# Gated bias sums as one stacked rounded product, a tanh for the tree router, an earlier router maximum

### Which function is being tuned?

```python
# L0_ffn: 8 experts, hidden 1024, the two largest gates kept
probs = softmax(xm @ Wg)
gates = probs where it is among the top 2, else 0
h = gelu(einsum('td,edh->teh', xm, W1) + b1)
y = einsum('teh,eho->teo', h, W2) + b2
out = einsum('te,teo->to', gates, y)

# L2_ffn: 8 experts, hidden 2048, the gates are the leaves of a binary tree of depth 3
for d in range(3):
    p = sigmoid(flat_x @ rw[off:off + n].T + rb[off:off + n])
    leaf = (leaf[:, :, None] * stack([1 - p, p], axis=2)).reshape(n_tok, 2 * n)
y = einsum('neh,ehd->ned', gelu(...w1, b1), w2) + b2
out = einsum('ned,ne->nd', y, leaf)

# L3_ffn: 8 experts, top 2 by logits, no biases, and a shared expert
topk_w = softmax(top_k(xf @ gate_w.T, 2))
```

### What was edited?

- The gates are written three times, 32 columns apart, into `gates3`, and turned as 72 rows. VectorE rounds them to fp32r and puts the rounding rest into the third group of rows. `b2` is loaded three times, and GpSimd, once the layer's first product is done, rounds it and puts the rest into the second group. The second bias is then one fp32r product of 72 rows in place of an fp32 product of 8 rows.
- That product and its addition to `X` move from step 3 to step 5, the transposed gates are read behind the split of step 3, and four more steps of each of these two pipelines stand outside the loop.
- The tree router's sigmoid becomes a tanh of half the logits; it runs behind the first activation, and a one-column Gelu ahead of the pipeline takes the first use of that function.
- The last router's maximum stands ahead of the split of its fourth chunk.
- Three more transpositions keep TensorE busy ahead of the second graph layer; the one-row opener of two banks lies in another buffer; GpSimd clears `b2` and `gates3` at the start.

```diff
-BRIDGE = {"l0g": 0, "l0f": 11, "l1g": 6, ...
+BRIDGE = {"l0g": 0, "l0f": 11, "l1g": 9, ...
+SEED_ROWS = 72
+SEED_AT = 5
...
     # GpSimd
+            pool.memset(b2[:], 0.0).then_inc(sm("b2_zero"), 1)
+            pool.memset(gates3[:], 0.0).then_inc(sm("gates3_zero"), 1)
+            def split_b2(loaded):
+                pool.wait_ge(sm(loaded), 48)
+                link(pool.tensor_copy(b2_hl[:], b2[:]))
+                rows = slice(32, 32 + E8)
+                pool.tensor_tensor(b2_hl[rows, :], b2[rows, :], b2_hl[rows, :].bitcast(F32), ALU.subtract).then_inc(
+                    sm("b2_split"), 1)
...
                 inv_std(tag)
+                if tag in ("l0f", "l2f"):
+                    pool.wait_ge(chunk_done, (G_L0F if tag == "l0f" else G_L2F) + 1)
+                    split_b2("b2_" + tag[:2])
     # ScalarE
-                    if s == 0 and (pipe.lead or pipe.routed == 0):
+                    if s == 0 and pipe is not L2F:
                         after0()
...
                         activate(s, it)
+                    if s == 0 and pipe is L2F:
+                        after0()
...
-                act.activation(row[:, 1, 0:7], row[:, 0, 0:7], ACT.Sigmoid).then_inc(sm("l2f_p"), 1)
+                act.activation(row[:, 4, 0:7], row[:, 0, 0:7], ACT.Tanh, scale=0.5).then_inc(sm("l2f_p"), 1)
...
             round_x("l2f", False)
+            act.activation(warm[:], mhalf[:], L2F.act)
+            plain_x("l2f", "xlo")
             round_chunk(G_L2F + 1 + AHEAD)
-            plain_x("l2f", "xlo")
     # TensorE
-                return pe.matmul(dst, gT[:], b2[0:E8, :], start=True, stop=True)
+                pe.wait_ge(sm("b2_split"), nth("seed", tag))
+                return pe.matmul(dst, gT3[:], b2_hl[:], start=True, stop=True)
...
-                    if s == 3 and seeded:
+                    if s == SEED_AT and it is None and seeded:
                         seed(pipe.tag, wt[0][:]).then_inc(sm("seed"), 1)
     # VectorE
+            def thrice(tag):
+                dve.wait_ge(sm("gates3_zero"), 1)
+                dve.tensor_copy(gates3[:, :, 0:E8], gates[:, 0:E8].unsqueeze(1).broadcast_to([P, 3, E8])).then_inc(
+                    sm("gates"), 1)
+            def split_gates(tag):
+                dve.wait_ge(sm("gT"), nth("gT", tag))
+                link(dve.tensor_copy(gT3[:], ms[0:SEED_ROWS, 0:P]))
+                low = slice(64, 64 + E8)
+                dve.tensor_tensor(gT3[low, :], ms[low, 0:P], gT3[low, :].bitcast(F32), ALU.subtract).then_inc(
+                    sm("gTs"), 1)
...
-                    if s == 3 and seeded:
-                        copy_gates(pipe.tag)
...
                     if s == 3 and seeded:
+                        split_gates(pipe.tag)
+                    if s == SEED_AT and it is None and seeded:
                         dve.wait_ge(sm("seed"), nth("seed", pipe.tag))
...
-                link(dve.tensor_scalar(q, p, -1.0, 1.0, ALU.mult, ALU.add))
+                link(dve.tensor_scalar(p, row[:, 4, 0:7], 0.5, 0.5, ALU.mult, ALU.add))
+                link(dve.tensor_scalar(q, row[:, 4, 0:7], -0.5, 0.5, ALU.mult, ALU.add))
...
             split_part(G_L3F + 2, 0, 4)
-            split_part(G_L3F + 3, 0, 4)
 
             def route_l3():
...
                 negative_max("l3f", E8)
+                split_part(G_L3F + 3, 0, 4)
```

More of the change, by code:

```diff
@@ L29 @@
 WIDE_SLOTS = 4
-BRIDGE = {"l0g": 0, "l0f": 11, "l1g": 6, "l1f": 35, "l2g": 20, "l2f": 23, "l3g": 11, "l3f": 3}
+BRIDGE = {"l0g": 0, "l0f": 11, "l1g": 9, "l1f": 35, "l2g": 20, "l2f": 23, "l3g": 11, "l3f": 3}
 BRIDGE_L3G_OUT = (15, 21)
 HOT_GROUP = 4
+SEED_ROWS = 72
+SEED_AT = 5
 HOTS_AHEAD = 5
@@ L81, in loops, with first_looped @@
     def loops(self):
[L82 to L87, removed]
+        return (self.n - 4) // 4 - (0 if self.lead else 1)
+    def first_looped(self):
+        return 4 if self.lead else 8
+L0F = Pipe("l0f", G_L0F, 16, 2, 0, 0, ACT.Gelu_apprx_tanh, biased=0, widened=0, rounded=2, routed=0)
+L2F = Pipe("l2f", G_L2F, 32, 4, 16, 8, ACT.Gelu, biased=16, widened=16 - WIDE_SLOTS, rounded=2, routed=0)
+L3F = Pipe("l3f", G_L3F, 18, 2, 16 + 32, 8 + 16, ACT.Silu, lead=2)
 COL_HALVES = [slice(0, D // 2), slice(D // 2, D)]
@@ L166, in gnn_ffn_kernel @@
         side = sb("side", [P, KC, 256])
-        b2 = sb("b2", [33, D])
+        b2 = sb("b2", [SEED_ROWS, D])
+        b2_hl = sb("b2_hl", [SEED_ROWS, D], F32R)
         brow = sb("brow", [65, D])
@@ L196, in gnn_ffn_kernel @@
         gT = sb("gT", [E8, P])
+        gates3 = sb("gates3", [P, 3, 32])
+        gT3 = sb("gT3", [SEED_ROWS, P], F32R)
         row = sb("row", [P, 8, E8])
@@ L204, in gnn_ffn_kernel @@
         sel_cols = sb("sel_cols", [P, E8])
-        opener = sb("opener", [1, D], mybir.dt.bfloat16)
+        opener = bias_hl[0:1, 0:D // 2].bitcast(mybir.dt.bfloat16)
         src_hot = raw[:, RAW_SLOTS - 2].rearrange("p c n -> p (c n)").rearrange("p (k n) -> p k n", n=P)
@@ L290, in early_loads @@
                 if g == 5:
-                    small(b2[0:E8, :], A["L0_ffn_b2"], "b2_l0")
+                    sp.wait_ge(sm("b2_zero"), 1)
+                    for top in (0, 32, 64):
+                        small(b2[top:top + E8, :], A["L0_ffn_b2"], "b2_l0")
                 if g == RAW_SLOTS - 2:
@@ L360, in _ @@
                       allow_small_or_imprecise_dtypes=True).then_inc(sm("consts"), 1)
-            pool.memset(opener[:], 0.0).then_inc(sm("opener"), 1)
+            pool.memset(b2[:], 0.0).then_inc(sm("b2_zero"), 1)
[6 more added lines that the diff above has]
+                    sm("b2_split"), 1)
+                pool.wait_ge(sm("b2_split"), 1 if loaded == "b2_l0" else 2)
             def inv_std(tag):
@@ L479, in step @@
                         seed_bias(pipe, s + 2, it)
-                    if s == 1 and pipe.routed == 1 and not pipe.lead:
-                        after0()
                 def activate(s, it=None):
@@ L499, in pipeline @@
                     step(s)
-                loops = pipe.loops() - (1 if pipe.biased is not None else 0)
+                loops = (pipe.n - 4) // 4 - (1 if pipe.biased is not None else 0)
                 with act.Fori(0, loops) as it:
@@ L598, in _ @@
                 small(l2_bias_row(e), A["L2_ffn_b1"][e:e + 1, :], "l2_bias_in")
-            small(b2[0:E8, :], A["L2_ffn_b2"], "b2_l2")
+            for top in (0, 32, 64):
+                small(b2[top:top + E8, :], A["L2_ffn_b2"], "b2_l2")
             round_x("l2g", True)
@@ L645, in _, with leaf_tanh @@
                     round_agg(s)
-            def leaf_sigmoid():
+            def leaf_tanh():
                 act.wait_ge(sm("l2f_tree"), 1)
-                act.activation(row[:, 1, 0:7], row[:, 0, 0:7], ACT.Sigmoid).then_inc(sm("l2f_p"), 1)
+                act.activation(row[:, 4, 0:7], row[:, 0, 0:7], ACT.Tanh, scale=0.5).then_inc(sm("l2f_p"), 1)
             act.wait_ge(sm("l2g_h"), E4)
@@ L654, in _ @@
             round_x("l2f", False)
+            act.activation(warm[:], mhalf[:], L2F.act)
+            plain_x("l2f", "xlo")
             round_chunk(G_L2F + 1 + AHEAD)
-            plain_x("l2f", "xlo")
-            pipeline(L2F, leaf_sigmoid)
+            pipeline(L2F, leaf_tanh)
             round_chunk(G_L3G + 2)
@@ L778, in turn_gates, with turn_gates3 @@
                 pe.transpose(ms[0:n, 0:P], gates[:, 0:n], ident[:]).then_inc(sm("gT"), 1)
+            def turn_gates3(tag):
+                pe.wait_ge(sm("gates"), nth("gates", tag))
+                pe.transpose(ms[0:SEED_ROWS, 0:P], gates3[:].rearrange("p a n -> p (a n)")[:, 0:SEED_ROWS],
+                             ident[:]).then_inc(sm("gT"), 1)
             def seed(tag, dst):
                 pe.wait_ge(sm("gTs"), nth("gTs", tag))
-                return pe.matmul(dst, gT[:], b2[0:E8, :], start=True, stop=True)
+                pe.wait_ge(sm("b2_split"), nth("seed", tag))
+                return pe.matmul(dst, gT3[:], b2_hl[:], start=True, stop=True)
             def pipeline(pipe, router, seeded, between=None):
@@ L807, in step @@
                     if s == 3 and seeded:
-                        turn_gates(pipe.tag, E8)
+                        turn_gates3(pipe.tag)
                     if 1 <= s <= pipe.n:
@@ L831, in step @@
                         between(s)
-                for s in range(4):
+                first = pipe.first_looped()
+                for s in range(first):
                     step(s)
                 with pe.Fori(0, pipe.loops()) as it:
-                    for s in range(4, 8):
+                    for s in range(first, first + 4):
                         step(s, it)
-                for s in range(4 + 4 * pipe.loops(), pipe.n + 2):
+                for s in range(first + 4 * pipe.loops(), pipe.n + 2):
                     step(s)
@@ L872, in _ @@
             weighted_edges(range(HOTS_AHEAD, EC))
-            pe.wait_ge(sm("opener"), 1)
+            pe.wait_ge(sm("bias_zero"), 1)
             for bank_ap in pre:
```

(22 more changed lines are left out.)

### What does the profiler show before the change?

The page is one execution under the profiler, slowest core; times in us unless marked ns, Lnnn a source line. Parts: engine busy times, 40 slices in busy tenths (PEclk is TensorE's granted clock), DMA queues, the critical chain, the costliest instruction groups (busy, mean ns, idle before and its releaser), DMA issues.

```text
span 553.8 us, 8444 instructions
## 1 busy us (share of the span) xinstructions
PE 541.4 (98%) x2820; PEld 450.8 (81%) x2820; DVE 498.4 (90%) x483; ACT 425.7 (77%) x442; POOL 98.7 (18%) x69
## 2 busy tenths in 40 slices
PE   7999999999999999999999999999999999999998
PEld 6787888888788897788888888888877778888887
DVE  5799999987788878999999999999988989989996
ACT  5787888884287879788888888888855297887883
POOL 2034331000000003344344344310000000000000
PEclk9999999998999999999999999999999999999999
DMA  7989999896269886889999999999972479899910
GB/s 297 378 279 425 419 419 380 338 334 261 80 229 324 311 318 263 303 320 364 332 359 365 348 357 360 341 352 335 423 288 85 153 269 399 333 369 353 343 58 20
DMA packets 27546, 170.08 MB, mean 307 GB/s; under 512 B 4777, under 2 KB 5162, under 8 KB 7547
## 3 DMA queue, kind: packets, MB, share of 16 engines
q1 hardware_dynamic: 26612, 167.84, 79.9%
q10 hardware_dynamic: 910, 1.93, 1.1%
HBM read 169.49 MB, written 0.26 MB: 307 GB/s over the span
## 4 chain that ended last, share of the span: by engine, by line
PE 87%; DVE 6%; ACT 2%; issue 1%; POOL 0%; DVEq 0%; ACTq 0%; POOLq 0%
PE pre L718 36%; PE y L718 33%; PE tp L746 5%; PE y L738 3%; PE pre L738 2%; DVE w_lo L1204 2%; PE wt L760 1%; ACT w_hi L422 1%; PE wt L1011 1%; PE ms L773 1%; PE ms L738 1%; PE tp L753 1%; DVE st_halves L1149 0%; PE wt L783 0%; DVE XN L1170 0%
## 5 line engine op out<-in xcount | busy, mean ns | idle before, releaser
L1204 DVE TENSOR_TENSOR w_lo<-raw,w_hi 128x2048 fp32r<-128x2048 f32 x144 | 337.8, 2370 | 24.4 <-ACT w_hi L422 23.4
L422 ACT ACTIVATE w_hi<-raw 128x2048 fp32r<-128x2048 f32 x152 | 287.9, 1917 | 0.0
L495 ACT ACTIVATE hT_hi<-tp 128x512 fp32r<-128x512 f32 x66 | 39.5, 599 | 53.9 <-PE tp L746 53.8
L718 PE MATMUL pre<-w_hi,x_hi 128*128 128x512 f32 x288 | 78.1, 393 | 1.1 <-ACT x_hi L435 1.1
L718 PE MATMUL pre<-w_lo,x_hi 128*128 128x512 f32 x288 | 77.5, 391 | 0.0
L718 PE MATMUL pre<-w_hi,x_lo 128*128 128x512 f32 x288 | 77.2, 390 | 0.0
L718 PE MATMUL y<-w_hi,hT_hi 128*128 128x512 f32 x252 | 73.9, 415 | 0.0
L718 PE MATMUL y<-w_lo,hT_hi 128*128 128x512 f32 x252 | 68.1, 392 | 0.0
L718 PE MATMUL y<-w_hi,hT_lo 128*128 128x512 f32 x252 | 67.7, 390 | 0.0
L718 PEld LDWEIGHTS pre<-w_hi,x_hi 128*128 128x128 f32 x288 | 53.3, 188 | 14.2 <-issue 2.7
L718 PEld LDWEIGHTS pre<-w_lo,x_hi 128*128 128x128 f32 x288 | 53.7, 188 | 12.0 <-DVE w_lo L1204 0.7
(11 more groups left out here) (365 smaller groups left out, 526.7 us busy)
## 6 DMA issues: line engine op xcount, KB each, us to landing
raw<-in_chunks SPq DMA_DIRECT2D x156, 1024.0 KB, 5.0
bias_wide<-in_L_ffn_b SPq DMA_DIRECT2D x4, 256.0 KB, 11.6
bias_wide<-in_L_ffn_b ACTq DMA_DIRECT2D x4, 256.0 KB, 6.3
side<-in_L_gnn_emb ACTq DMA_DIRECT2D x1, 512.0 KB, 6.5
affine<-in_L_ffn_W SPq DMA_DIRECT2D x1, 512.0 KB, 6.4
side<-in_L_ffn_W SPq DMA_DIRECT2D x1, 512.0 KB, 11.0
affine<-in_L_gnn_ln_g SPq DMA_DIRECT2D x2, 256.0 KB, 7.1
affine<-in_L_gnn_ln_b SPq DMA_DIRECT2D x2, 256.0 KB, 7.9
```

Of the source, the lines that this page charges most:

```text
L422: act.activation(w_hi[:, g % SPLIT_SLOTS], raw[:, g % RAW_SLOTS], ACT.Copy).then_inc(w_hi_ready, 4)
L495: act.activation(hT_hi[:, (s - 1) % 2], tp[:].rearrange("p (c n) -> p c n", n=P), ACT.Copy).then_inc(hT_hi_ready, 1)
L718: last = pe.matmul(dst, xs[:, k], ws[:, k], start=start and i == 0, stop=stop and i == len(passes) - 1, skip_group_check=seeded)
L1204: dve.tensor_tensor(w_lo[:, i], raw[:, g % RAW_SLOTS], w_hi[:, i].bitcast(F32), ALU.subtract).then_inc(w_lo_ready, 4)
```

### How long did it take before?

| what | value |
|---|---|
| median of 3 runs | 555.38 us (553.8 to 555.59) |
| the profiled execution, its time | 555.58 us |
| the profiled execution, its span | 553.8 us |
| TensorE busy | 541.4 us, 98% of the span |
| VectorE busy | 498.4 us, 90% |
| ScalarE busy | 425.7 us, 77% |
| GpSimd busy | 98.7 us, 18% |
| chain that ended last | TensorE 87%, VectorE 6%, ScalarE 2% |

### What was expected?

TensorE was taken to bound all three expert layers, VectorE and ScalarE holding it only at each layer's start. Gains of 0.5 + 1.0 + 0.7 + 0.6 = 2.8 us off 555.4 gave 552.6 us, range 551.2 to 554.8.

### What happened to the run time?

Run time went up by 1.1%.

The changed kernel takes 560.22 us (median of 4 executions, 559.57 to 561.31). The kernel before takes 554.72 us beside it. The ratio is 1.011, with a 95% interval of 1.0089 to 1.013, so the change makes the kernel 5.5 us slower. The profiled execution took 559.57 us, with a span of 557.8 us.

A forecast was written before the change was run, and what follows sets the result against it.

The forecast's parts named there:

- The second-bias product: Both biased layers: one pass of 0.48 us replaces two holding TensorE 1.3 us in all; 1.0 us less in each.
- The late broadcasts of the first layer: First layer: first broadcast near 41 us, ScalarE stands some 2.5 us, slack of two chunks absorbs most; 0.5 us gain left.
- The same in the tree layer: Tree layer: the sum has no term for late broadcasts there; only its way to the slower side counts them.
- its way to the slower side: Both biased layers: late broadcasts starve bias copies, 2 us each beyond slack, against 1.6 us gained; about 557.5 us; slower 0.08.
- The tree router by tanh: Tree layer: activation behind the first product removes TensorE's 0.45 us wait and about 0.25 us at next bias copy; 0.7 us.
- The last router's maximum ahead of a split: Last layer: ScalarE's rounding about 1.4 us earlier removes `w_lo` waits, the 0.34 us and one like it; 0.6 us.
- Three more transpositions, forecast to cost nothing: Ahead of the second graph layer: the three transpositions lie in a wait and cost nothing.

### Why was the prediction wrong?

The forecast was 552.6 us, faster, and the kernel took 560.2 us, slower. The main cause is the place of GpSimd's split of the second biases: it stands between the reciprocal deviation and the first broadcast of first biases, so ScalarE's copies of these biases wait, and TensorE behind them. With every part of the change kept and this split alone moved, the kernel took 551.8 us, 8.4 us less; with the split alone (on 8 rows of 480 columns) added to the old kernel it took 566.9 us, 11.5 us more.

- **The second-bias product, forecast at 1.0 us off in each of two layers.** It held. The product held TensorE for 1.05 us before and its successor starts 0.24 us behind its start now; the wait of 0.24 us ahead of it in the first layer is gone as well. With the split out of the way the first expert layer was 0.9 us shorter than before and the tree layer 1.5 us, which includes the router.
- **The late broadcasts of the first layer, forecast to leave 0.5 us of gain.** This is the step that failed. The mechanism was named: the preparation of the first broadcast, 9.32 us without any wait in the profile, starts only when the broadcast is next in line, so a split ahead of it pushes it back. What failed are the sizes, and one term was missing. The forecast let the split shift the broadcast from 33.52 to about 41 us, which, behind GpSimd's wait for the first product, leaves some 2 us for the split itself. It took 5.7 us (2.41 and 3.21), beside VectorE's splits of chunks; the same two instructions took 1.87 us where they ran ahead of those. From the reciprocal deviation to the first broadcast it was 21.8 us instead of 9.9 us. So ScalarE stood 7.11 us where the forecast had 2.5 us. TensorE stood 4.01 and 0.66 us: the two chunks in reserve absorbed about 2.4 us, close to the 2 us that the forecast gave them, and the rest went through. The missing term is the clock: behind this idle time TensorE ran at 1.2 GHz for one product and the transpositions behind it, which cost about 3.2 us more. Waits and clock come to some 7.8 us, and the layer takes 7.7 us beyond the run with the split moved (108.67 against 101.01 us).
- **The same in the tree layer, forecast not to matter.** Missed: the prediction had it only as its way to the slower side. ScalarE waited 3.18 us, and the layer took 196.89 us against 194.94 us with the split moved, so 2.0 us were lost and the layer's gain of 1.5 us with them. That way to the slower side, where the chance of any slower outcome was put at 0.08, had 2 us lost in each of the two layers: the tree layer lost as much, the first layer nearly four times that. (Its own figures, 4 us lost and 1.6 us gained on 555.4 us, give 557.8 us and not 557.5 us.)
- **The tree router by tanh, forecast at 0.7 us.** The mechanism held and the size was too high: from the layer's first product to its third it was 6.87 us instead of 7.30 us (6.84 us with the split moved), so 0.4 to 0.5 us.
- **The last router's maximum ahead of a split, forecast at 0.6 us.** Missed: the stretch to the end took 118.0 us after and 118.1 us before. ScalarE's rounding did move up, and the wait of 0.34 us for `w_lo` went. The second such wait did not go: a product later a weight load waited 0.58 us for `w_lo`, where it had waited 0.43 us, so the two waits together shrank by only 0.2 us. VectorE's last step of the first hidden rows also began earlier, 8.9 us after the layer's first product instead of 9.5 us, but both times ahead of TensorE's need for them:

```profile
450.11 0.75 DVE L1326 SCALAR_TENSOR_TENSOR h<-y,rstd,h 128x512 f32<-128x512 f32 x1
...
458.01 0.75 PEld L744 LDWEIGHTS y<-w_lo,hT_hi 128*128 128x128 f32 x4 [0.58 <-DVE w_lo L1235]
```

- **Three more transpositions, forecast to cost nothing.** They cost nothing. The graph layer behind them took 1.0 us less in the profiled execution, but the same 1.0 us shows in the run that added only the split to the old kernel and kept the old number. The profiled execution of the kernel before had a granted clock of 0.50 in this stretch, from 127 to 130 us, so no gain is claimed.

With the split moved, the change is worth about 2.5 us in the traces, 0.9 us in the first expert layer, 1.5 us in the tree layer and at most 0.1 us in the last; without the late broadcasts the forecast's terms for these come to 1.0, 1.7 and 0.6 us.

The Trainium skill's page "GPSIMD Engine Reference" (section "Instruction dispatch") states that the first call of a freshly loaded GpSimd kernel pays about 6 us for loading its code, with no instruction in the profile. The gaps ahead of the first broadcasts are of this size in the tree layer (5.86 to 7.60 us in the five traces) and longer in the first layer (8.27 to 10.73 us); that they are such a load was not tested. The Trainium skill's page "SBUF — State Buffer" (section "Who interferes with whom") states that a VectorE instruction with two SBUF inputs contends with a GpSimd instruction that reads SBUF. The trace agrees: the rounding rest took 3.21 us beside VectorE's two-input splits, two of which took 4.90 us there instead of 4.49 us, and it took 1.26 us where none of them ran.

### What carries over to other kernels?

An engine that is busy for 18% of the span can still be on the path: ask what its next deadline is, and how much lies between. Work put into its idle time delays whatever stands behind it in the same queue, the preparation without an instruction included; here the first broadcast came 11.9 us late where ScalarE had some 5 us to spare. Price an instruction for such a slot from a row with the same neighbour running, and look for a slot behind the deadline or in a stretch that is otherwise idle: with the split in such places no bias copy waited for a broadcast.

### What did the runs show of the hardware?

- GpSimd's idle time without a wait stood at each turn from a TENSOR_TENSOR to a broadcast ahead of the biased layers, and, with the split moved behind the first four broadcasts, in both directions (9.62 us to the TENSOR_TENSOR, 8.95 us back in the first layer), while a CAST right behind a broadcast started at once. That the turn between these kinds is the cause was seen in the traces, and not tested by itself.
- The same rounding of 72 by 512 on GpSimd took 0.61, 0.99, 1.79, 2.41 and 2.69 us in these runs, and the rest of 8 by 512 took 1.26 to 3.23 us; the longest of either came beside VectorE's two-input splits. In return, with the split right behind the reciprocal deviation, two normalisations of 128 by 256 on VectorE took 2.02 us instead of 0.73 us.
- After TensorE had stood for 4.0 us it ran at 1.2 GHz and had 2.4 GHz again some 7 us later. The tree layer's stand of 1.13 us left the clock up. The length of a stand alone did not tell: with the split right behind the reciprocal deviation, two stands of 0.53 and 0.90 us in the first layer were followed by the lower clock, and two of 0.65 and 0.91 us in the tree layer were not.
- A tanh between two Gelus ran without a table load on ScalarE; the sigmoid in its place had one of 1.28 us ahead of it and one behind it.
